# Graph attention layers on one core: VectorE's and GpSimd's two-operand work moved apart, scales joined, masks kept in DRAM

**Profiler page.** One profiled execution on the slowest core, in us unless ns is written; L12 is line 12 of the kernel. 1 busy time (PEld: TensorE's weight loads), 2 busy tenths in 40 slices (PEclk: granted clock), 3 DMA queues, 4 the chain that ended last, 5 costly groups with the idle time before them and its releaser, 6 DMA issues. The chain is left out here.

```text
span 1542.7 us, 27728 instructions
## 1 busy us (share of the span) xinstructions
PE 1286.5 (83%) x7696; PEld 1137.8 (74%) x7696; DVE 1254.6 (81%) x2888; ACT 1057.3 (69%) x1915; POOL 863.6 (56%) x940
## 2 busy tenths in 40 slices
PE   2697888889888888989888889888987788887895
PEld 1586788778877877878678777877876677776794
DVE  6678888878887888888878887888888888888766
ACT  2577677767776777777677767776777566677763
POOL 3645654564455346655654454455477675666775
PEclk9799899989998999999889989999999888998997
DMA  8323421221121342212221211133122232222321
GB/s 241 121 87 111 116 76 55 82 69 42 41 69 55 96 160 75 83 55 74 78 68 42 69 55 41 41 124 111 56 70 92 77 103 71 68 68 91 95 96 55
DMA packets 134634, 126.40 MB, mean 82 GB/s; under 512 B 18352, under 2 KB 118960, under 8 KB 134576
## 3 DMA queue, kind: packets, MB, share of 16 engines
q1 hardware_dynamic: 127824, 121.63, 25.4%
q10 hardware_dynamic: 6752, 4.08, 1.0%
HBM read 83.51 MB, written 42.17 MB: 81 GB/s over the span
## 5 line engine op out<-in xcount | busy, mean ns | idle before, releaser
L709 ACT ACTIVATE ps_hid<-ps_hid,b_cols 128x512 f32<-128x512 f32 x384 | 253.0, 659 | 302.8 <-PE ps_hid L1177 287.4
L1173 PE MATMUL ps_hid<-ht_hi,w_hi 128*128 128x512 f32 x768 | 284.5, 456 | 192.1 <-DVE act_lo L945 190.1
L945 DVE TENSOR_TENSOR act_lo<-ps_hid,act_hi 128x512 fp32r<-128x512 f32 x384 | 251.5, 683 | 167.5 <-ACT act_hi L712 166.8
L1194 PE MATMUL ps_mlp<-w_hi,act_hi 128*128 128x256 f32 x1536 | 377.0, 284 | 2.9 <-DMA w_lo<-w_parts 2.9
L1195 PE MATMUL ps_mlp<-w_lo,act_hi 128*128 128x256 f32 x1536 | 372.7, 281 | 0.0
L1173 PEld LDWEIGHTS ps_hid<-ht_hi,w_hi 128*128 128x128 f32 x768 | 160.6, 221 | 246.9 <-DVE act_lo L945 212.9
L1194 PEld LDWEIGHTS ps_mlp<-w_hi,act_hi 128*128 128x128 f32 x1536 | 290.6, 189 | 3.4 <-DMA w_lo<-w_parts 3.3
L1195 PEld LDWEIGHTS ps_mlp<-w_lo,act_hi 128*128 128x128 f32 x1536 | 290.5, 189 | 0.1
L1173 PE MATMUL ps_hid<-ht_hi,w_lo 128*128 128x512 f32 x768 | 271.9, 439 | 0.0
L1177 PE MATMUL ps_hid<-ht_lo,w_hi 128*128 128x512 f32 x768 | 269.2, 435 | 0.0
L523 POOL TENSOR_SCALAR scratch<-moments 128x4 f32<-128x4 f32 x112 | 42.3, 378 | 376.9 <-DVE moments L911 368.0
(11 more groups left out here) (78 smaller groups left out, 2126.4 us busy)
## 6 DMA issues: line engine op xcount, KB each, us to landing
z_parts<-res SPq DMA_DIRECT2D x47, 512.0 KB, 2.7
zt_raw<-z_parts SPq DMA_DIRECT2D x188, 128.0 KB, 2.9
adj_in<-in_adj_dram SPq DMA_DIRECT2D x47, 256.0 KB, 5.3
sj_rows<-sj_parts SPq DMA_DIRECT2D x46, 256.0 KB, 5.3
w_raw<-in_x_dram SPq DMA_DIRECT2D x15, 512.0 KB, 7.3
out_dram<-w_raw SPq DMA_DIRECT2D x15, 512.0 KB, 7.9
X<-in_x_dram SPq DMA_DIRECT2D x5, 1024.0 KB, 9.1
w_raw<-in_L_gnn_W_dram SPq DMA_DIRECT2D x4, 1024.0 KB, 13.4
```

The costliest lines, as they stand in the source:

```text
L709: act.activation(ps_hid[c % 3][:, :], ps_hid[c % 3][:, :], ACT.Gelu, bias=col(b1_cols, u, c)).then_inc(gelu_done, 1)
L945: dve.tensor_tensor(act_lo[:, c, :], ps_hid[c % 3][:, :], act_hi[:, c, :].bitcast(F32), ALU.subtract).then_inc(act_lo_done, 1)
L1173: pe.matmul(dst, w[:, k, cols], moving(ht_hi, k), start=(n + k == 0), stop=False)
L1194: pe.matmul(dst, act_hi[:, c, tok], w2_hi[:, c, :], start=(c == 0), stop=False)
```

**Old kernel.**

| | before |
|---|---|
| time, median of 3 runs | 1544.37 us (1542.6 to 1546.41) |
| the profiled execution: its time | 1544.46 us |
| its span | 1542.7 us |
| TensorE matmul busy | 1286.5 us (83%) |
| VectorE busy | 1254.6 us (81%) |
| ScalarE busy | 1057.3 us (69%) |
| GpSimd busy | 863.6 us (56%) |
| mean granted TensorE clock | 0.903 of full speed |
| DMA moved | 126.40 MB |

**Task.**

```python
mask = adj.astype(float32) + eye(n) > 0
for l in range(3):
    si = x @ attn_w[l, :d]
    sj = x @ attn_w[l, d:]
    scores = si[:, :, None] + sj[:, None, :] + attn_b[l]
    scores = where(scores >= 0, scores, 0.2 * scores)
    attn = softmax(where(mask, scores, -inf), axis=-1)
    agg = einsum('bij,bjd->bid', attn, x)
    h = layernorm(x + agg, g1[l], beta1[l])
    ff = gelu(h @ W1[l] + b1[l], approximate=False) @ W2[l] + b2[l]   # 256 -> 1024 -> 256
    x = layernorm(h + ff, g2[l], beta2[l])
y = layernorm(input + x)        # without scale and shift
```

**Patch.** GpSimd's order in a step becomes: residual scale, one set of scales for the first normalisation of unit t + 2 and the second one of unit t - 1, residual shift, weight pieces, offsets, and then the update of X. VectorE adds the mixing and takes both sets of statistics between the low parts, and its work on two SBUF operands (scores, dots, x_low, h_low) comes after them. TensorE mixes after chunk 1 instead of after chunk 7. ScalarE takes x_high after the second gelu, and the first normalisation right after the gelus. The comparison of the adjacency goes to a tile of its own, is stored to DRAM in the first layer, and is loaded in the others instead of the adjacency. In the last layer GpSimd, not VectorE, adds the input. The diff, cut:

```diff
+        masks = nc.dram_tensor("masks", [NG, P, T], F32, kind="Internal").ap()
...
+            def store_mask(u):
+                hold(sp, blocked_done, u + 1)
+                sp.dma_start(masks[bass.ds(u, 1), :, :].rearrange("o p f -> p (o f)"), blocked[:, :]
+                             ).then_inc(mask_stored, 16)
+            def load_mask(u):
+                sp.wait_ge(mask_stored, 16 * NG)
+                hold(sp, offset_done, G * u)
+                sp.dma_start(blocked[:, :], masks[bass.ds(group(u), 1), :, :].rearrange("o p f -> p (o f)")
+                             ).then_inc(mask_in, 16)
...
@@ gpsimd @@
-            def offsets(u):
-                pool.wait_ge(blocked_done, u + 1)
+            def offsets(u, known=False):
+                if known:
+                    pool.wait_ge(mask_in, 16 * (u - NG + 1))
+                else:
+                    pool.wait_ge(blocked_done, u + 1)
+                if not (isinstance(u, int) and u == 0):
+                    pool.wait_ge(neg_scores_done, u)
                 hold(pool, neg_si_done, u + 1)
                 for b in range(G):
-                    pool.tensor_scalar(offset[:, b * N:(b + 1) * N], offset[:, b * N:(b + 1) * N], MASKED,
+                    pool.tensor_scalar(offset[:, b * N:(b + 1) * N], blocked[:, b * N:(b + 1) * N], MASKED,
                                        neg_si[:, b:b + 1], ALU.mult, ALU.add).then_inc(offset_done, 1)
...
+            def inverse_deviations(variances, means, scratch, exponents, norm_step, first):
                 var, rstd, nmean, shift = (scratch[:, i, :] for i in range(4))
+                pool.tensor_scalar(var, variances, EPS, None, ALU.add).then_inc(norm_step, 1)
+                pool.tensor_scalar(nmean, means, -1.0, None, ALU.mult).then_inc(norm_step, 1)
+                pool.wait_ge(norm_step, first + 2)
+                pool.tensor_tensor(rstd, var, exponents, ALU.pow).then_inc(norm_step, 1)
+                pool.wait_ge(norm_step, first + 3)
                 pool.tensor_tensor(shift, nmean, rstd, ALU.mult).then_inc(norm_step, 1)
+            def scales(e, mix=True, close=True):
+                if mix:
+                    pool.wait_ge(moments1_done, G * e + G)
+                    hold(pool, z1_done, G * e)
+                if close:
+                    pool.wait_ge(moments2_done, G * (e - 3) + G + 1)
+                    hold(pool, z2_done, G * (e - 3) + 1)
+                inverse_deviations(moments[:, :, :, 1].rearrange("p i b -> p (i b)"),
+                                   moments[:, :, :, 0].rearrange("p i b -> p (i b)"), scratch, minus_half[:, :],
+                                   norm_step, 4 * e)
...
+            def add_input(u):
+                n = u - LAST
+                hold(pool, x_step, 2 * u + 3)
+                hold(pool, y_in, 16 * n + 16)
+                if not (isinstance(n, int) and n == 0):
+                    hold(pool, stored, 16 * n)
+                pool.tensor_tensor(y, xg(u), x_input, ALU.add).then_inc(res3_done, 1)
...
                 if ahead:
                     scale_residual(t + 1)
+                if mix or close:
+                    scales(t + 2, mix, close)
+                if ahead:
+                    shift_residual(t + 1)
+                if out:
+                    normalise3(t - 2)
                 if piece is not None:
                     split_piece(*piece)
-                if ahead:
-                    shift_residual(t + 1)
-                if close:
-                    scales2(t - 1)
-                if mix:
-                    scales1(t + 2)
-                if out:
-                    normalise3(t - 2)
+                if dots:
+                    offsets(t + 4, known)
                 if before_last:
                     shift_last_input()
                 if close and update and not before_last:
                     scale_x(pool, t - 1)
                     shift_x(pool, t - 1)
-                if dots:
-                    offsets(t + 4)
+                if add:
+                    add_input(t - 1)
@@ scalar @@
                     for c in range(KF):
                         gelu(t, c)
+                        if scores and not head and c == 1:
+                            x_high(t + 3)
...
+                if mix and not head:
+                    normalise1(t + 2)
                 if scores:
                     softmax_numerators(t + 3)
-                if ahead:
+                if ahead and not head:
                     h_high(t + 1)
-                if mix:
-                    normalise1(t + 2)
+                if close and update:
+                    normalise2(t - 1)
                 if scores:
                     pt_high(t + 3)
-                    x_high(t + 3)
-                if close and update:
-                    normalise2(t - 1)
@@ vector @@
                 low(0)
+                if close:
+                    statistics2(t - 1, 0)
                 low(1)
+                if close:
+                    statistics2(t - 1, 1)
+                if mix and not head:
+                    add_mix(t + 2, 0)
+                    add_mix(t + 2, 1)
                 low(2)
+                if mix and not head:
+                    statistics1(t + 2, 0)
                 if close:
-                    statistics2(t - 1)
                     aggregate2(t - 1)
                 low(3)
+                if mix and not head:
+                    statistics1(t + 2, 1)
                 low(4)
+                if mix and not head:
+                    aggregate1(t + 2)
                 low(5)
+                if out and scores:
+                    statistics3(t - 2, part=0)
+                low(6)
+                if out and scores:
+                    statistics3(t - 2, part=1)
+                low(7)
+                if out:
+                    aggregate3(t - 2)
                 if scores:
                     masked_scores(t + 3)
                     leaky_minimum(t + 3)
-                low(6)
-                low(7)
-                if mix:
-                    add_mix(t + 2, 0)
-                    add_mix(t + 2, 1)
-                    statistics1(t + 2)
-                    aggregate1(t + 2)
-                if scores:
-                    invert_sums(t + 3)
-                if out:
-                    add_input(t - 2)
-                    statistics3(t - 2)
-                    aggregate3(t - 2)
-                if ahead:
-                    h_low(t + 1)
+                if mix and not head:
+                    z_blocks(t + 2)
                 if dots:
-                    compare(t + 4)
+                    if not known:
+                        compare(t + 4)
                     token_dots(t + 4, 0, ...)
-                if mix:
-                    z_blocks(t + 2)
-                if scores:
-                    pt_low(t + 3)
-                    x_low(t + 3)
                 if dots:
                     token_dots(t + 4, 1)
+                if scores and not out:
+                    x_low(t + 3)
+                    invert_sums(t + 3)
+                if ahead and not head:
+                    h_low(t + 1)
+                if scores and out:
+                    x_low(t + 3)
+                    invert_sums(t + 3)
+                if scores:
+                    pt_low(t + 3)
@@ tensor @@
                         first_product(t, c, first_of)
+                        if mix and c == (KF - 1 if head else 1):
+                            mix_neighbours(t + 2)
-                if mix:
-                    mix_neighbours(t + 2)
                 if mlp:
                     second_product(t, 0, first_of)
                     second_product(t, 1)
+                    second_product(t, 2)
                 if scores:
                     transpose_probs(t + 3)
                 if mlp:
-                    second_product(t, 2)
                     second_product(t, 3)
```

More of the change, by code:

```diff
@@ L297, in run_steps @@
[L297 to L299 removed]
+                    step(l * NG + 1 + PIECES + j, piece=(l + 1, 2, j), known=l > 0)
+                with eng.Fori(1 + 2 * PIECES, NG - 4) as g:
+                    step(l * NG + g, known=l > 0)
@@ L300, in run_steps @@
+            step(U - 3, add=True, out=True, dots=False, scores=False)
+            step(U - 2, add=True, out=True, dots=False, scores=False, mix=False)
+            step(U - 1, out=True, before_last=True, dots=False, scores=False, mix=False, ahead=False)
+            step(U, out=True, tail=True, update=False, dots=False, scores=False, mix=False, mlp=False, ahead=False)
             finish()
@@ L370, in turn_z @@
             def turn_z(u):
+                if not (isinstance(u, int) and u == 1):
+                    hold(sp, zt_in, 16 * C * (u - 1))
                 sp.wait_ge(z1_blocks_done, u)
@@ L417, in start, with step @@
                 load_adj(3)
+                store_mask(2)
+                store_mask(3)
                 spread_sj(3)
                 sp.wait_ge(adj_landed, 48)
```

(50 more changed lines are left out.)

151 lines of the change are left out of this document (75 added, 76 removed).

**Outcome.** The edit saved 15.9% of the run time.

The kernel after takes 1299.01 us (median of 4 runs, 1297.51 to 1299.37), the kernel before 1544.6 us beside it (4 runs, 1542.6 to 1546.41). The ratio is 0.8408, with a 95% interval from 0.8394 to 0.8423: 245.6 us less, faster by 15.9%.

The account below looks back on a forecast made before the run. TensorE was taken to set the pace, stopping for VectorE's low parts: 190 us idle plus 75 us at half clock, at most 265 us, would give about 1280 us; with about 60 us kept back, 1340 us, range 1275 to 1425.

Parts of the forecast that it names:

- The stall of VectorE beside GpSimd's two-operand updates: VectorE's last dots and bias operation stand still during GpSimd's updates of X: 4 us on the path, TensorE idle 190.1 us.
- The step that failed: Holding scale_x and shift_x behind the offsets makes GpSimd's updates fall on VectorE's PSUM work, against the 190 us stall.
- The term that was missing: Mixing moved to the second chunk, statistics and add_mix filling gaps between low parts, x_high among ScalarE's gelus: no separate price.
- The clock: After each stop TensorE's matmul pairs take 1.05 us instead of 0.63: some 1.6 us a unit, 75 us in all.
- The part held back: About 60 us, a little over 1 us a unit, kept for new collisions, later joint scales and x_high on ScalarE.
- The at-most figure: TensorE's idle time plus its half-clock stretches: at most 190 + 75 = 265 us goes, giving about 1280 us.
- The named collision: GpSimd's shift_residual and weight pieces, now behind the joint scales, can meet VectorE's masked_scores: 1 to 2.5 us each.
- The rival: Joint scales and longer VectorE tail make h_low wait 4.9 us plus half clock each unit: 1580 us; slower 0.06.
- The other two named parts: The compare dropped in two layers, and joint scales waiting for the first normalisation's moments after the fifth low part; neither priced alone.

Follow-up runs that it names:

- 4 us of delay a unit: The kernel after with twelve more statistics instructions on VectorE ahead of add_mlp in each unit, results unread: 1413.16 us.
- 8 us of delay: The kernel after with twenty-four idle statistics instructions on VectorE ahead of add_mlp in each unit: 1609.0 us.

**Why the prediction was right, and where its reasons were not.**

The prediction was 1340 us (1275 to 1425, faster at 0.91), and the kernel took 1299.01 us. Direction and size were right. The main cause of the outcome is that TensorE hardly stops for VectorE within a unit any more: its wait for the low parts of the hidden chunks fell from 190.1 to 7.2 us, and with the stops went the stretches at half clock (mean granted clock 0.903 before, 0.979 after). The reorder on which the prediction counted for this was not what brought it in the kernel after; that the time came out inside the range all the same is in that part luck.

- **The stall of VectorE beside GpSimd's two-operand updates.** The prediction took it from a dot of 2.61 us and a bias operation of 2.10 us, each ending as an update ends. That was right: in the kernel after they take 0.42 and 0.20 us. The trace before has VectorE wait for a whole instruction of GpSimd: the 128x4 bias operation began at 824.88 us and ended at 826.98, as the update beside it did (826.96). The Trainium skill, "SBUF — State Buffer", section "SBUF: two separate sides", states this of the port pair that the two engines share: it is locked for a whole instruction and the loser fully blocks. The trace agrees.
- **The step that failed: what parts the two engines.** The prediction said that holding the update of X behind the offsets does it, and counted the whole stall on that. With that reorder alone in the kernel before, the time was 1430.23 us: 113 of the 246 us. The dots and the bias operation ran undisturbed, but the scores met GpSimd's other work instead (1.20 and 1.88 us for their two instructions, against 0.72 and 0.84), and 95.8 us of TensorE's wait were left. With the hold undone in the kernel after, the time was 1293.65 us, no slower. What parts the two there, by the trace, is the order of the other engines: VectorE makes all its dots ahead of x_low and h_low and has finished them and the bias operation (720.5 us) before ScalarE ends the normalisation that releases the update (722.5 us).
- **The term that was missing: the order within the unit.** The prediction named the moved mixing and statistics but gave them no price, and booked x_high among ScalarE's gelus as a cost. With x_high and x_low put back to the end of the unit, the kernel after took 1408.43 us, 109 us more: the mixing after chunk 1 needs x_low early, and x_low at the end met GpSimd's update (2.15 us instead of 1.23) and stopped TensorE for 75.1 us in all. So x_high among the gelus was no cost but a condition; the 109 us are not the worth of the early mixing itself.
- **The clock.** The prediction gave the half-clock stretches 75 us. With the change TensorE's busy time fell by 85.1 us for the same matmuls, so the term was right in kind and about right in size. Alone it is worth less: sixteen matmuls a unit in TensorE's stop of the kernel before, whose results nobody reads, kept the clock at 0.984 and made that kernel 55 us faster (1488.64 against 1543.43), with the collision untouched; the stop itself, added matmuls and wait together, grew from 190.1 to 214.5 us. The Trainium skill, "TensorE: Matmul & The Clock Gate", section "What's actually happening", states that activity is what releases the throttle; the trace agrees, since these matmuls were enough to lift the clock from 0.903 to 0.984.
- **The part held back.** The prediction allowed 265 us at most and kept 60 of them for new collisions, 1 to 2.5 us each, the residual shift beside the scores among them. The at-most figure nearly came: 182.9 us of TensorE's wait for the low parts and 85.1 us of busy time, 268 in all. The span fell by 245.7 us, so some 22 us came back and not 60; 12.0 of them are a new wait for the low part of h and 7.2 a longer wait for the second weights (10.1 us, 2.9 before). The named collision is there (the addition of the scores takes 2.53 us instead of 0.69), but only part of it is on the path: with the residual shift moved behind the offsets the time was 1282.49 us, 16.5 us less. This over-sized term is the distance between 1340 and 1299 us.
- **The rival**, 1580 us, had a new wait of two updates (4.9 us) on the low part of h in each unit, with half clock behind it. The wait is there, but by the profile's page of the kernel after it is 12.0 us in all, and the clock was 0.979.
- **The other two named parts matter little.** With the adjacency loaded and compared in every unit again, instead of the masks from DRAM, the kernel took 1303.32 us, 4.3 us more. With two sets of scales instead of the joint one it took 1286.94 us, 12 us less: the joint set is a small loss in this kernel.

How the remaining gain divides between the early mixing, the statistics between the low parts and the early normalisation is open: the mixing alone can't be put back without the engines waiting for each other, and the others weren't tried one by one.

**What to carry to other kernels.**

When two engines block one another, look at what releases each of the colliding instructions before reordering one of them: here either engine's order parted them, and the one that the prediction named was not needed. Price a stop of TensorE as the idle time plus the pairs at half clock behind it, but only if TensorE is what the chunks behind the stop wait for: the half clock cost 55 us in one kernel and next to nothing in another, where VectorE was catching up anyway. After a large gain, try the small parts singly; the place of the residual shift and the joint scales, each taken alone, cost over 10 us here.

**What the runs showed of the hardware.**

- Idle matmuls made a kernel faster: 720 of them, 3.90 us for sixteen, took 55 us off the kernel before, and its granted clock rose from 0.903 to 0.984.
- The clock went by single stops more than by their sum. With 4 us of delay a unit TensorE waited 104.7 us in all for the low parts, at most 2.1 us at a time, and the clock stayed at 0.981. With GpSimd's reorder alone in the kernel before it waited less in sum, 95.8 us, in stops of up to 4.4 us, and the clock was 0.955. With 8 us of delay it stopped 5.30 us in one piece and then ran at half clock (0.50) for some 6 us. The length of a stop alone did not decide: in the run with GpSimd's reorder the pairs behind one stop of 2.09 us took 1.06 us, behind another of 2.10 us 0.62.
- The block works in both directions. GpSimd's four offset instructions took 3.54 us while VectorE made x_low and h_low, and 1.78 us where GpSimd made its update of X first and so put them beside VectorE's PSUM work (one unit each).
- A power on GpSimd took 1.04 us for 128x4 elements and 1.67 us for 128x8.
